# Adjacency product: fifteen sections of 512 rows in two loads each, in place of twelve of 640 rows in three

**Trace summary.** How to read it: one execution, slowest core, us unless ns; L and a number is a source line. 1 busy time by engine, 2 the same in 40 slices (tenths; PEclk the granted TensorE clock), 3 DMA queues, 4 the chain that set the end, 5 groups by cost and what they waited for, 6 DMA issues and landing times.

```text
span 645.2 us, 8247 instructions
## 1 busy us (share of the span) xinstructions
PE 517.2 (80%) x3720; PEld 277.0 (43%) x3720; DVE 40.4 (6%) x52; ACT 48.3 (7%) x76; POOL 0.7 (0%) x6
## 2 busy tenths in 40 slices
PE   0096897797888697897797797797897897999888
PEld 0043443343444343443443443343443443444687
DVE  3920000000000000000000000000000000000100
ACT  0000200200100200100200200200100100200201
POOL 0000000000000000000000000000000000000000
PEclk9998989989899988889989979989889889899979
DMA  9999999999999999999999999999999999999995
GB/s 382 416 455 426 418 454 425 421 454 425 421 454 425 421 454 425 421 454 425 418 457 425 418 457 425 418 457 425 418 457 425 418 457 406 430 444 416 428 423 236
DMA packets 8356, 274.80 MB, mean 426 GB/s; under 512 B 1056, under 2 KB 1440, under 8 KB 2080
## 3 DMA queue, kind: packets, MB, share of 16 engines
q1 hardware_dynamic: 7920, 272.63, 98.1%
q10 hardware_dynamic: 432, 2.10, 0.8%
HBM read 272.63 MB, written 2.10 MB: 426 GB/s over the span
## 4 chain that ended last, share of the span: by engine, by line
DMA 69%; PE 30%; issue 0%; SPq 0%; ACT 0%; DVE 0%; POOLq 0%
DMA adj_ring<-adj_sections 57%; PE acc L192 26%; DMA adj_ring<-adj_single 6%; DMA adj_ring<-adj_last 6%; PE acc L218 3%; PE z L229 0%; PE z L225 0%; SPq L138 0%; SPq L129 0%; SPq L128 0%; SPq L154 0%; ACT sq L251 0%; ACT std L254 0%; POOLq L169 0%; DVE xc L304 0%
## 5 line engine op out<-in xcount | busy, mean ns | idle before, releaser
L192 PE MATMUL acc<-adj_ring,xd 128*64 128x320 f32 x3072 | 463.7, 466 | 120.1 <-POOLq L169 116.5
L192 PEld LDWEIGHTS acc<-adj_ring,xd 128*64 128x64 f32 x3072 | 231.4, 147 | 347.1 <-POOLq L169 128.1
L237 ACT COPY aggT<-acc 128x320 f32<-128x320 f32 x12 | 5.1, 426 | 544.6 <-PE acc L192 544.6
L291 DVE TENSOR_REDUCE sq_sum<-sq 128x5 f32<-128x320 f32 x12 | 5.9, 488 | 540.0 <-ACT sq L239 540.0
L218 PE MATMUL acc<-adj_ring,xd 128*64 128x128 f32 x512 | 32.6, 292 | 4.7 <-POOLq L177 4.7
L218 PEld LDWEIGHTS acc<-adj_ring,xd 128*64 128x64 f32 x512 | 31.2, 149 | 5.5 <-POOLq L177 5.3
L237 ACT ACT_TABLE_LOAD x12 | 15.4, 1283 | 1.2 <-DVE eps L268 1.1
L242 ACT ACT_TABLE_LOAD x12 | 15.4, 1283 | 0.2
L198 PE MATMUL z<-xc,ident 128*128 x24 | 9.7, 485 | 0.0
L204 PE MATMUL z<-ident,aggT 128*128 128x128 f32 x48 | 8.0, 289 | 0.0
L204 PEld LDWEIGHTS z<-ident,aggT 128*128 128x128 f32 x48 | 6.3, 190 | 3.6 <-ACT aggT L237 3.6
(11 more groups left out here) (20 smaller groups left out, 18.6 us busy)
## 6 DMA issues: line engine op xcount, KB each, us to landing
adj_ring<-adj_sections SPq DMA_DIRECT2D x22, 6400.0 KB, 36.5
adj_ring<-adj_sections SPq DMA_DIRECT2D x11, 7680.0 KB, 33.3
adj_ring<-adj_single SPq DMA_DIRECT2D x4, 2048.0 KB, 33.5
adj_ring<-adj_last SPq DMA_DIRECT2D x1, 6400.0 KB, 32.6
adj_ring<-adj_last SPq DMA_DIRECT2D x1, 5120.0 KB, 35.6
adj_ring<-adj_last SPq DMA_DIRECT2D x2, 2560.0 KB, 34.9
adj_ring<-adj_last SPq DMA_DIRECT2D x1, 3840.0 KB, 32.7
adj_ring<-adj_single SPq DMA_DIRECT2D x2, 1536.0 KB, 15.8
```

Of the source, the lines that this page charges most:

```text
L192: last = nc.tensor.matmul(acc[h * D:(h + 1) * D, 0:HALF], xd[:, b, :], adj_ring[:, at:at + HALF], start=(b == 0), stop=(b == ROWS - 1))
L237: nc.scalar.copy(aggT[:, :], acc[:, 0:HALF]).then_inc(acc_copied, 1)
L291: nc.vector.tensor_reduce(sq_sum[:, :], sq[:, :, :], AX.X, ALU.add).then_inc(sq_summed, 1)
```

**Old kernel.**

| what | value |
|---|---|
| time, median of 3 runs | 647.06 us (646.95 to 647.54) |
| time of the profiled execution | 646.93 us |
| its span, first to last instruction | 645.2 us |
| TensorE matmul busy | 517.2 us (80%) |
| VectorE, ScalarE busy | 40.4 us, 48.3 us |
| mean granted TensorE clock | 0.917 of full |
| queue that loads: packets, MB, share of 16 engines' span | 7920, 272.63, 98.1% |
| mean rate over the span | 426 GB/s |
| chain of work that ended last | DMA 69%, PE 30% |

**Reference program.**

```python
keep = (u >= 0.1).astype(x.dtype)
x_drop = x * keep / (1.0 - 0.1)
y = x + jnp.matmul(adj, x_drop)
out = (y - mean(y)) / sqrt(var(y) + 1e-5)     # over the 64 columns of each row
```

**Modification.** The section becomes 512 rows (4 blocks), and there are 15 of them. Each contraction block takes one matmul of 512 columns; even blocks add into the lower half of `acc`, odd blocks into the upper. The closing matmuls add the halves with `fold`. The ring shrinks to 128 KB a partition. Thirteen sections come in two loads of 32 contraction blocks (64 KB a partition), the section after them in 24, 20, 20, and the last in 20, 16, 12, 8, 8 as before. The four single blocks are untouched.

```diff
-HALF = 320
-WIDTH = 2 * HALF
+WIDTH = 512
-SECTIONS = 12
+SECTIONS = 15
-LOADS = [24, 20, 20]
-LAST_LOADS = [20, 16, 12, 8, 8]
+LOADS = [32, 32]
+END_LOADS = [[24, 20, 20], [20, 16, 12, 8, 8]]
+LOOPED = SECTIONS - len(END_LOADS)
...
-            with sp.Fori(1, SECTIONS - 1) as g:
+            with sp.Fori(1, LOOPED) as g:
                 for k, first in enumerate(starts(LOADS)):
 
                     sp.wait_ge(groups_used, (g - 1) * GROUPS + (first + LOADS[k]) // GROUP)
                     piece = slice(first * WIDTH, (first + LOADS[k]) * WIDTH)
                     sp.dma_start(adj_ring[:, piece],
                                  load_of(adj_sections[g], LOADS, k, WIDTH)).then_inc(adj_loaded[k], 16)
...
                     for b in range(c * GROUP, (c + 1) * GROUP):
-
-                        for h in range(2):
-                            at = b * WIDTH + h * HALF
-                            last = nc.tensor.matmul(acc[h * D:(h + 1) * D, 0:HALF], xd[:, b, :],
-                                                    adj_ring[:, at:at + HALF],
-                                                    start=(b == 0), stop=(b == ROWS - 1))
+                        h = b % 2
+                        last = nc.tensor.matmul(acc[h * D:(h + 1) * D, :], xd[:, b, :],
+                                                adj_ring[:, b * WIDTH:(b + 1) * WIDTH],
+                                                start=(b < 2), stop=(b >= ROWS - 2))
                     last.then_inc(groups_used, 1)
...
-                for k in range(HALF // P):
-                    nc.tensor.matmul(z[:, k * P:(k + 1) * P], aggT[:, k * P:(k + 1) * P], ident[:, :],
-                                     start=False, stop=False)
-                for h in range(2):
-                    last = nc.tensor.matmul(z[h * D:(h + 1) * D, HALF - D:HALF], aggT[:, HALF - D:HALF],
-                                            ident[:, h * D:(h + 1) * D], start=False, stop=True)
+                for k in range(CB):
+                    last = nc.tensor.matmul(z[:, k * D:(k + 1) * D], aggT[:, k * P:(k + 1) * P], fold[:, :],
+                                            start=False, stop=(k == CB - 1))
...
-                nc.scalar.copy(aggT[:, :], acc[:, 0:HALF]).then_inc(acc_copied, 1)
+                nc.scalar.copy(aggT[:, :], acc[:, :]).then_inc(acc_copied, 1)
```

More of the change, by code:

```diff
@@ L37, in starts, with build @@
     return [sum(sizes[:k]) for k in range(len(sizes))]
-def build(nc, x, adj_sections, adj_last, adj_single, u, out):
+def build(nc, x, adj_sections, adj_end, adj_single, u, out):
     f32 = mybir.dt.float32
@@ L69, in build @@
         xd_sum = sb("xd_sum", [P, ROWS])
-        aggT = sb("aggT", [P, HALF])
+        aggT = sb("aggT", [P, WIDTH])
         sq = sb("sq", [P, CB, D])
@@ L87, in build @@
         adj_loaded = [sem(f"adj_loaded{i}") for i in range(len(LOADS))]
-        last_loaded = [sem(f"last_loaded{i}") for i in range(len(LAST_LOADS))]
+        end_loaded = [[sem(f"end_loaded{e}_{i}") for i in range(len(END_LOADS[e]))] for e in range(len(END_LOADS))]
         single_loaded = [sem(f"single_loaded{i}_{k}") for i in range(SINGLES) for k in range(len(SINGLE_LOADS[i]))]
@@ L139, in _ @@
                                  load_of(adj_sections[g], LOADS, k, WIDTH)).then_inc(adj_loaded[k], 16)
[L140 to L143, removed]
+            for e, sizes in enumerate(END_LOADS):
+                for k, first in enumerate(starts(sizes)):
+                    sp.wait_ge(groups_used, (LOOPED + e - 1) * GROUPS + (first + sizes[k]) // GROUP)
+                    piece = slice(first * WIDTH, (first + sizes[k]) * WIDTH)
+                    sp.dma_start(adj_ring[:, piece], load_of(adj_end[e], sizes, k, WIDTH)).then_inc(end_loaded[e][k], 16)
             n = 0
@@ L163, in _ @@
                                     base=0, pattern=[[-1, P]], channel_multiplier=1).then_inc(ident_ready, 1)
-            with pool.Fori(0, SECTIONS - 1) as g:
+            with pool.Fori(0, LOOPED) as g:
                 for k in range(len(LOADS)):
@@ L169, in _ @@
                     pool.sem_inc(groups_landed, LOADS[k] // GROUP)
-            for k in range(len(LAST_LOADS)):
-                pool.wait_ge(last_loaded[k], 16)
-                pool.sem_inc(groups_landed, LAST_LOADS[k] // GROUP)
+            for e, sizes in enumerate(END_LOADS):
+                for k in range(len(sizes)):
+                    pool.wait_ge(end_loaded[e][k], 16)
+                    pool.sem_inc(groups_landed, sizes[k] // GROUP)
             n = 0
@@ L316, in section @@
     def section(g):
-        a = by_block[g * CB:(g + 1) * CB]
-        pairs = a[:CB - 1].reshape(CB // 2, 2, ROWS, P, P).transpose(2, 3, 1, 0, 4).reshape(ROWS, P, 2, HALF - D)
-        return np.concatenate([pairs, a[CB - 1].reshape(ROWS, P, 2, D)], axis=3).reshape(ROWS, P, WIDTH)
+        return by_block[g * CB:(g + 1) * CB].transpose(1, 2, 0, 3).reshape(ROWS, P, WIDTH)
     def loads(a, sizes):
@@ L325, in loads @@
                                for first, size in zip(starts(sizes), sizes)])
-    adj_sections = np.stack([loads(section(g), LOADS) for g in range(SECTIONS - 1)])
-    adj_last = loads(section(SECTIONS - 1), LAST_LOADS)
+    adj_sections = np.stack([loads(section(g), LOADS) for g in range(LOOPED)])
+    adj_end = np.stack([loads(section(LOOPED + e), sizes) for e, sizes in enumerate(END_LOADS)])
     adj_single = np.stack([loads(by_block[SINGLE_ROW0 + i], SINGLE_LOADS[i]) for i in range(SINGLES)])
     nc = bacc.Bacc("TRN2", target_bir_lowering=False, num_devices=1)
-    arrays = {"x": np.ascontiguousarray(x), "adj_sections": adj_sections, "adj_last": adj_last,
+    arrays = {"x": np.ascontiguousarray(x), "adj_sections": adj_sections, "adj_end": adj_end,
               "adj_single": adj_single, "u": np.ascontiguousarray(L0_gnn_u)}
```

**Forecast.** The transfer queue was taken to bound the kernel. TensorE's use of a load plus 2.7 us fixed time came to 18.5 to 19.0 us against 19.4 us of transfer, so no gap and about 647.5 us; range 645 to 661 us.

**Outcome.** Run time went up by 1.8%.

The changed kernel takes 659.33 us (652.82 to 661.25, 4 runs) against 647.04 us (646.95 to 647.54): ratio 1.0176, 95% interval 1.0155 to 1.0196, so slower by 12.3 us. The profiled execution took 657.91 us, its span is 656.1 us, 10.9 us longer than before. The changed kernel's runs also scatter more, over 8.4 us against 0.6 us.

The account below looks back on a forecast made before the run.

Parts of the forecast that it names:

- the likeliest case: Whole kernel: the queue just stays fed, about no change, 647.5 us; chance of within 0.2%: 0.43.
- the strongest way to a loss: Section loop: scatter of engines and clock exceeds the margin, some 26 loads each leave about 0.5 us, 660 us; slower: 0.40.
- What bounds the kernel: Where the change acts: the transfer queue sets the time, share 1.00 at 432 GB/s, TensorE busy 40.98 of 48.40 us.
- The rate of 64 KB rows: Section loads: rows of 64 KB add a tenth of a per cent at most, a gain under 1 us.
- The margin of one load in flight: Two-load ring: use plus fixed time, 18.5 to 19.0 us, fit under 19.4 us, with 0.4 to 0.9 us to spare.
- TensorE's time for a half: Section loop: 32 blocks of 512 columns take TensorE 16.3 and 15.8 us, scaled from 24 blocks of 640.
- the fixed time of a load: Each load: 2.7 us beyond its transfer, read from the first two loads at the start of the run.

**Why the prediction was right and wrong.**

The measured 659.3 us lies in the forecast range of 645 to 661 us, but the likeliest case, no change at 647.5 us, missed; the time is close to the 660 us given for the strongest way to a loss.

**What bounds the kernel: right.** The transfer queue sets the time in the kernel before, and in the changed one the queue with the gaps that it is left with. Over the middle of the run the kernel before moves 433 GB/s and the changed one 423, and that accounts for all 11 us by which the profiled executions differ.

**The rate of 64 KB rows: right.** The forecast was a gain under 1 us from rows of 64 KB in place of 50 and 60. With the columns of TensorE's matmuls halved in the changed kernel, so that its loads are issued early, the same two loads of 64 KB rows a section took 646.0 us against 646.9 before.

**The margin of one load in flight: this step failed.** The prediction held that TensorE's time for a half (the 32 blocks of one load, 15.8 to 16.3 us) and the fixed time of a load (2.7 us, from issue to landing beyond the transfer) fit under one transfer of 19.4 us, so that the queue "just stays fed". Neither term is a single size. Of the 26 halves eight took 13.95 us and the others 15.4 to 16.8; their mean, 15.4 us, is below the forecast, but the slow ones are what counts. The fixed term was too small. It had been read from a load at the start of the run; the seven loads at which the DMA engines stood longest without a packet (one 64 KB row, moved by one of the 16 engines) landed 21.9 to 24.4 us after their issue, 2.6 to 5.1 us above the 19.35 us of the transfer, and five of the seven 4.0 us or more. Where it cost most, 16.8 us of a half and 4.6 us of fixed time stood against 19.35, and the landings there are 21.47 us apart. (Both terms are read from this gap, so they describe it and do not prove it.) The forecast took a margin of under a microsecond, with both its terms uncertain by more than that, for no loss.

**The way to a loss: right in size on average, only in part in mechanism.** It said that the scatter of the clock and of the 16 DMA engines leaves about 0.5 us at each of 26 loads. Landings in the loop are 19.87 us apart on average against 19.35 when fed. But most loads lost little: seven of the 25 steps between landings hold 10.1 of the 12.9 us, and about half of the loss is packets that took longer behind a restart of the queue, which the prediction did not have. The 0.5 us was worked out from no measurement, so it is partly luck that the time came out so close to 660 us.

**The main cause** is the loss of lookahead (loads that are in flight or landed when the next is issued): only one load is in flight when the next can be issued, and TensorE gives a half back, for its place in the ring to be loaded again, too late for the queue to stay fed. Cutting the same ring into four loads of 16 blocks, with everything else of the change kept but the row length (32 KB), brought 648.0 us against 659.3; taking one load of lookahead from the kernel before brought 676.1 us. What makes the give-back late enough to leave gaps is TensorE's clock, which is lower after most waits for a landing: with matmuls of no use behind both halves of a section, the clock stayed at 1.00, each half but the first took 13.95 us, and the kernel 647.6 us. Filling one of the two idle stretches gave 655.2 us, but there the added matmuls also held up the start of the next half. It looks as if the loss feeds itself (a gap makes TensorE wait longer, the wait lowers its clock, and the slower half is given back later still), but no run tests that alone, and from 353 to 431 us of the profiled execution the landings are again 19.3 to 19.4 us apart, with halves of 16.1 and 15.5 us among them. The kernel before has such idle stretches too (granted clock 0.90 over its middle); with a second load in flight it moves 433 GB/s all the same.

Open are two things. The packets of one restart show where more than 2.7 us goes: the last engine's first packet came 3.5 us after the issue, and it took 3.2 us in place of 2.4. Why engines start so far apart, and why their first packets take longer, no run shows. The first and the last of a load's 16 parts landed 0.6 us apart at the start of the run and up to 2.8 us later, but a spread of 1.9 us also stood in the run with halved columns, which moved 434 GB/s. And with four loads the kernel is still about 1 us above the kernel before; this was not pursued.

**What to carry to other kernels.**

With a ring of two loads, the next load can only be issued when half the ring is used, so use time plus the whole fixed time must stay below one load's transfer time, at the worst of both; with the same ring cut into four loads, three stand behind the one in use, and the time was 648.0 us, about 1 us above the kernel before. The Trainium skill (DMA: Bandwidth & Descriptors, Rules for kernel authors) has it that the fixed setup cost of a DMA overlaps with compute when the DMA is issued early and waited for late; the runs agree, with 423 GB/s where loads were issued late and 432 where they were early. Where an engine with a clock gate waits in every round, take its speed behind a wait, not its mean, for the time at which it gives a buffer back.

**What was not expected of the hardware.**

More work on TensorE made the kernel faster by 11.7 us, because it kept the granted clock at 1.00. Where the queue had run dry and the load of 268.98 us restarted it, packets of the same 64 KB took up to 3.56 us against 2.42 us in a fed queue. An idle stretch of 1.9 us, behind the few closing matmuls of a section, could already be followed by a half of 15.65 us in the changed kernel, while 2.1 us behind added matmuls was followed by 13.96 us. And a mean granted clock of 0.75 over the middle, the lowest of all runs, went with the shortest time, 646.0 us, in the run with halved columns: there nothing waited for what the clock delayed.
